# Transformer stage of a four-stage kernel: another order of VectorE's work in a step, maxima taken negated, exponentials waiting head by head

## The diff under test

VectorE's step gets another order. The application of the second norm (lag 5) moves ahead of the maxima. The maxima are taken with negate=True and written to one of two alternating sets of columns, so the negation by its own instruction and its semaphore go; the maxima of row b wait for the exponentials of row b-2. The first residual (lag 4) moves from before the softmax scaling to behind it, the first norm's application (lag 1) behind the second norm's statistics, and the statistics of lag 0 from the end of the step to ahead of the addition of lag 7. ScalarE waits for a head's maxima before that head's exponentials, instead of for all. The other engines' programs are unchanged.

```diff
--- before.py
+++ after.py
@@ -978,8 +978,9 @@
         h2_hi_c = h2_hi_f[:, :].rearrange("p (a n) -> p a n", a=2)
         h2_lo_c = h2_lo_f[:, :].rearrange("p (a n) -> p a n", a=2)
         tiny_c = w_d[:, 512:528].rearrange("p (a n) -> p a n", a=4)
+        top_c = tiny_c[:, 0:2, :]
         LAG_C = 7
-        names_c = ("qk_mm qk v_mm v s_mm:2 mx:2 nm ex:4 rc p:2 pt_mm:2 pt0 pt1 av at wo z1 h_mm:2 hid:2 gl:2 w2 z2 h2hi h2lo")
+        names_c = ("qk_mm qk v_mm v s_mm:2 mx:2 ex:4 rc p:2 pt_mm:2 pt0 pt1 av at wo z1 h_mm:2 hid:2 gl:2 w2 z2 h2hi h2lo")
         w1_hi_ready, w1_lo_ready = sem("w1_hi_ready"), sem("w1_lo_ready")
         S = signals(names_c, batches=2 * B)
         L, L2 = norm_signals(0, batches=2 * B), norm_signals(1, batches=2 * B)
@@ -1100,13 +1101,13 @@
                         .then_inc(S["at"], 1)
                 if s.live(3):
                     b = s.b(3)
-                    act.wait_ge(S["nm"], S.n("nm", b + 1))
                     act.wait_ge(S["pt_mm"], S.n("pt_mm", b * 2))
                     for h in range(2):
+                        act.wait_ge(S["mx"], S.n("mx", b * 2 + h + 1))
                         for t in range(NT):
                             k = h * NT + t
                             nc.scalar.activation(Pc[:, h, t, :], banks[3 + h][:, t * T:(t + 1) * T], ACT.Exp,
-                                                 bias=tiny_c[:, 1, k:k + 1], accum_out=tiny_c[:, 2, k:k + 1])\
+                                                 bias=top_c[:, s.p(3), k:k + 1], accum_out=tiny_c[:, 2, k:k + 1])\
                                 .then_inc(S["ex"], 1)
                 if s.live(2):
                     b, p = s.b(2), s.p(2)
@@ -1162,20 +1163,16 @@
                         dve.wait_ge(w1_hi_ready, l + 1)
                         nc.vector.tensor_tensor(out=w1_lo_c[l], in0=col(PACK_C, pc[l], "w1"),
                                                 in1=w1_hi_c[l].bitcast(fp32), op=ALU.subtract).then_inc(w1_lo_ready, 1)
+                if s.live(5):
+                    norm_apply(dve, L2, 1, s.b(5), s.p(5), Z, row=s.row(5))
                 if s.live(3):
                     b = s.b(3)
-                    dve.wait_ge(S["nm"], S.n("nm", b))
+                    dve.wait_ge(S["ex"], S.n("ex", (b - 1) * 4))
                     for h in range(2):
                         dve.wait_ge(S["s_mm"], S.n("s_mm", b * 2 + h + 1))
-                        nc.vector.reduce_max(tiny_c[:, 0, h * NT:(h + 1) * NT],
-                                             banks[3 + h][:, :].rearrange("p (t n) -> p t n", t=NT), axis=AX)\
-                            .then_inc(S["mx"], 1)
-                    dve.wait_ge(S["mx"], S.n("mx", b * 2 + 2))
-                    dve.wait_ge(S["ex"], S.n("ex", b * 4))
-                    nc.vector.tensor_scalar(tiny_c[:, 1, :], tiny_c[:, 0, :], -1.0, None, ALU.mult)\
-                        .then_inc(S["nm"], 1)
-                if s.live(5):
-                    norm_apply(dve, L2, 1, s.b(5), s.p(5), Z, row=s.row(5))
+                        nc.vector.tensor_reduce(top_c[:, s.p(3), h * NT:(h + 1) * NT],
+                                                banks[3 + h][:, :].rearrange("p (t n) -> p t n", t=NT), AX, ALU.max,
+                                                negate=True).then_inc(S["mx"], 1)
                 if s.live(2):
                     pk = pc[s.layer(2)]
                     b, p = s.b(2), s.p(2)
@@ -1186,12 +1183,6 @@
                                                              scalar=col(PACK_C, pk, bias), in1=tab[:, j, :],
                                                              op0=ALU.add, op1=ALU.mult)
                     ins.then_inc(S["qk"], 1)
-                if s.live(4):
-                    b = s.b(4)
-                    dve.wait_ge(S["wo"], S.n("wo", b + 1))
-                    nc.vector.tensor_tensor(out=Z[:, at(s.row(4)), :, :],
-                                            in0=banks[7][:, 0:T].rearrange("p (a t n) -> p a t n", a=1, t=NT),
-                                            in1=Z[:, at(s.row(4)), :, :], op=ALU.add).then_inc(S["z1"], 1)
                 if s.live(3):
                     b = s.b(3)
                     dve.wait_ge(S["ex"], S.n("ex", b * 4 + 4))
@@ -1204,17 +1195,29 @@
                             ins = nc.vector.tensor_scalar(Pc[:, h, t, :], Pc[:, h, t, :], tiny_c[:, 3, k:k + 1], None,
                                                           ALU.mult)
                         ins.then_inc(S["p"], 1)
-                if s.live(1):
-                    norm_apply(dve, L, 0, s.b(1), s.p(1), Z, row=s.row(1))
+                if s.live(4):
+                    b = s.b(4)
+                    dve.wait_ge(S["wo"], S.n("wo", b + 1))
+                    nc.vector.tensor_tensor(out=Z[:, at(s.row(4)), :, :],
+                                            in0=banks[7][:, 0:T].rearrange("p (a t n) -> p a t n", a=1, t=NT),
+                                            in1=Z[:, at(s.row(4)), :, :], op=ALU.add).then_inc(S["z1"], 1)
                 if s.live(4):
                     dve.wait_ge(S["z1"], S.n("z1", s.b(4) + 1))
                     norm_stats(dve, L2, 1, s.b(4), s.p(4), Z, row=s.row(4))
+                if s.live(1):
+                    norm_apply(dve, L, 0, s.b(1), s.p(1), Z, row=s.row(1))
                 if s.live(5):
                     b, p = s.b(5), s.p(5)
                     dve.wait_ge(S["h2hi"], S.n("h2hi", b + 1))
                     dve.wait_ge(S["h_mm"], S.n("h_mm", (b - 1) * 2))
                     nc.vector.tensor_tensor(out=h2_lo_c[:, p, :], in0=h2T[:, p, :], in1=h2_hi_c[:, p, :].bitcast(fp32),
                                             op=ALU.subtract).then_inc(S["h2lo"], 1)
+                if s.live(0):
+                    if s.layer(0) == 0:
+                        dve.wait_ge(SCZ["z"], SCZ.n("z", s.b(0) + 1))
+                    else:
+                        dve.wait_ge(S["z2"], S.n("z2", s.row(0) + 1))
+                    norm_stats(dve, L, 0, s.b(0), s.p(0), Z, row=s.row(0))
                 if s.live(7):
                     b, p = s.b(7), s.p(7)
                     dve.wait_ge(S["w2"], S.n("w2", b + 1))
@@ -1232,12 +1235,6 @@
                 if s.live(7) and s.layer(7) == 1:
                     dve.wait_ge(S["z2"], S.n("z2", s.b(7) + 1))
                     gate_z(dve, SCX, s.row(7), s.p(7), s.half(7))
-                if s.live(0):
-                    if s.layer(0) == 0:
-                        dve.wait_ge(SCZ["z"], SCZ.n("z", s.b(0) + 1))
-                    else:
-                        dve.wait_ge(S["z2"], S.n("z2", s.row(0) + 1))
-                    norm_stats(dve, L, 0, s.b(0), s.p(0), Z, row=s.row(0))
                 if s.layer(-2) == 0 or s.layer(-1) == 0:
                     modulate_dve(dve, SCZ, LCX, first_layer(s))
             pipeline_of_two_layers(dve, LAG_C, step, lead=2)
```

## What the kernel has to compute

```python
def _layer(x, sinu, ln1_g, ln1_b, ln2_g, ln2_b, wq, bq, wk, bk, wv, bv, wo, w1, b1, w2):
    xl = _ln(x, ln1_g, ln1_b)
    q, k, v = xl @ wq + bq, xl @ wk + bk, xl @ wv + bv      # 2 heads of 64
    # rotary on q and k
    probs = jax.nn.softmax(jnp.einsum('bqhd,bkhd->bhqk', q / math.sqrt(DPH), k), axis=-1)
    att = jnp.einsum('bhqk,bkhd->bqhd', probs, v).reshape(b_, s_, h_)
    x = x + att @ wo
    xl2 = _ln(x, ln2_g, ln2_b)
    hid = xl2 @ w1 + b1
    hid = hid * jax.nn.sigmoid(1.702 * hid)
    return x + hid @ w2
```

## Where the time went without the edit

| | |
|---|---|
| median of 3 runs | 1434.1 us (1430.96 to 1435.7) |
| profiled execution | 1437.04 us, span 1435.1 us |
| busy, share of the span | PE 90%, DVE 72%, ACT 70%, POOL 36% |
| transformer stage | first maximum at 766.2 us, last at 1060.0 us |
| mean granted TensorE clock | 0.96 of full speed |

### Its profile

The page is one execution under the profiler, slowest core; times in us unless marked ns, Lnnn a source line. Parts: engine busy times, 40 slices in busy tenths (PEclk is TensorE's granted clock), DMA queues, the critical chain, the costliest instruction groups (busy, mean ns, idle before and its releaser), DMA issues.

```text
span 1435.1 us, 31473 instructions
## 1 busy us (share of the span) xinstructions
PE 1284.8 (90%) x9376; PEld 1121.4 (78%) x9376; DVE 1040.2 (72%) x3073; ACT 998.6 (70%) x2787; POOL 517.0 (36%) x741
## 2 busy tenths in 40 slices
PE   5999996799999999999976889999985899899997
PEld 3777775699999999999974677887774666678886
DVE  4555554577777777777868889998886788676775
ACT  1222222699999999999964777888873888666665
POOL 1333332153233233332345433222225564144555
PEclk8999996799999999999997999999997999999999
DMA  7000000200000000000000000000000000000001
GB/s 269 2 6 5 5 6 4 114 3 3 4 3 2 4 2 2 2 2 5 3 9 23 14 13 8 2 3 7 6 9 27 19 17 9 2 12 12 23 12 30
DMA packets 23643, 25.21 MB, mean 18 GB/s; under 512 B 2016, under 2 KB 22496, under 8 KB 23152
## 3 DMA queue, kind: packets, MB, share of 16 engines
q1 hardware_dynamic: 23536, 23.91, 5.3%
HBM read 21.70 MB, written 2.20 MB: 17 GB/s over the span
## 4 chain that ended last, share of the span: by engine, by line
PE 28%; DVE 12%; issue 6%; ACT 5%; POOL 1%; DVEq 0%; DMA 0%; POOLq 0%; ACTq 0%
PE bank L263 4%; PE bank L1070 4%; PE bank L264 3%; PE bank L1439 3%; PE bank L265 3%; DVE w_d L1566 2%; PE bank L1003 2%; PE bank L1015 1%; DVE st L290 1%; PE bank L1026 1%; ACT w_a L1457 1%; DVE xn L327 1%; PE bank L335 1%; PE bank L1080 1%; DVE w_d L1170 1%
## 5 line engine op out<-in xcount | busy, mean ns | idle before, releaser
L817 ACT ACTIVATE w_ab<-bank,pb 128x256 f32<-128x256 f32 x512 | 259.4, 507 | 17.2 <-PE bank L265 15.4
L908 DVE TENSOR_TENSOR lo_b<-w_ab,hi_b 128x512 fp32r<-128x512 f32 x256 | 185.5, 725 | 111.0 <-ACT hi_b L818 107.8
L818 ACT ACTIVATE hi_b<-bank,pb 128x256 fp32r<-128x256 f32 x512 | 261.8, 511 | 0.0
L925 POOL TENSOR_TENSOR sT<-sT,w_b 128x256 f32<-128x256 f32 x112 | 103.4, 923 | 259.3 <-DVE w_b L843 259.1
L263 PE MATMUL bank<-xp_hi,w_hi 128*128 128x256 f32 x512 | 167.4, 327 | 6.7 <-ACT hi_b L818 6.0
L311 POOL TENSOR_TENSOR ve<-mv,epsilons 128x2 f32<-128x2 f32 x128 | 34.2, 267 | 325.5 <-DVE mv L294 325.3
L263 PE MATMUL bank<-hi_b,w_hi 128*128 128x256 f32 x512 | 143.3, 280 | 0.3 <-DVE lo_b L908 0.3
L265 PE MATMUL bank<-xp_hi,w_lo 128*128 128x256 f32 x512 | 143.3, 280 | 0.0
L264 PE MATMUL bank<-xp_lo,w_hi 128*128 128x256 f32 x512 | 143.2, 280 | 0.0
L265 PE MATMUL bank<-hi_b,w_lo 128*128 128x256 f32 x512 | 142.9, 279 | 0.0
L264 PE MATMUL bank<-lo_b,w_hi 128*128 128x256 f32 x512 | 142.9, 279 | 0.0
(11 more groups left out here) (246 smaller groups left out, 3764.9 us busy)
## 6 DMA issues: line engine op xcount, KB each, us to landing
pw<-in_pw SPq DMA_DIRECT2D x1, 4096.0 KB, 15.1
gate<-modrow SPq DMA_DIRECT2D x64, 64.0 KB, 2.8
modb<-modrow SPq DMA_DIRECT2D x32, 128.0 KB, 2.9
X<-in_x SPq DMA_DIRECT2D x4, 512.0 KB, 10.8
out<-X SPq DMA_DIRECT2D x8, 256.0 KB, 2.7
pd<-in_pd SPq DMA_DIRECT2D x1, 1993.0 KB, 10.0
pa<-in_pa SPq DMA_DIRECT2D x1, 1921.5 KB, 10.1
pc<-in_pc SPq DMA_DIRECT2D x2, 773.5 KB, 5.1
```

What stands on the lines that cost most here:

```text
L817: nc.scalar.activation(r_b[:, k % 2, x], src, ACT.Relu, bias=bias)
L818: ins = nc.scalar.activation(hi_b[:, k % 4, x], src, ACT.Relu, bias=bias)
L908: nc.vector.tensor_tensor(out=lo_b[:, k % 4, :], in0=r_b[:, k % 2, :], in1=hi_b[:, k % 4, :].bitcast(fp32), op=ALU.subtract).then_inc(SB[" ...
L925: nc.gpsimd.tensor_tensor(out=sT[:, p, :], in0=sT[:, p, :], in1=gated_b[:, e % 2, :], op=ALU.add).then_inc(SB["s"], 1)
```

## On the chip

Run time went up by 0.52%.

The changed kernel takes 1441.2 us (median of 5 runs, 1439.91 to 1443.86) against 1434.1 us before: the ratio is 1.0052, 95% interval 1.0035 to 1.0070. It is slower by 7.1 us.

The account below looks back on a forecast made before the run. The prediction took a ring through nearly full VectorE to bound looped steps, and PE to work without a gap around 945 us. About 3.5 us gained and 1.5 us given back made 1431.5 us, range 1425 to 1437 us.

Parts of the forecast that it names:

- VectorE's round bounds the looped steps: Looped steps with modulation: VectorE almost full, 76.65 of 86 us, in a ring with the MLP's last matmul group and exponentials.
- the sum: Looped step with modulation: -0.46 - 0.24 - 0.32 + 0.74 = -0.28 us a step.
- the 0.24 us wait ahead of the second addition: Looped step: VectorE's idle 0.24 us ahead of the addition should vanish, since statistics now fill it.
- the new wait ahead of the reciprocal: Looped step: VectorE waits 0.74 us for the exponentials in place of 0.32 us, from 2.83 us against 1.29 + 0.8 us.
- the time between maxima and normalisation: Looped step: 0.46 us with the negation, from the maxima's end (834.08) to the normalisation (834.54), should go.
- a looped step gains 0.28 us: Looped steps with modulation: -0.28 us each, discounted to 0.2 us over some 14 to 18 steps, about 3.5 us.
- the written-out steps of the second layer rise from 8.87 to 9.07 us: Around 945 us, without modulation or gating: VectorE's round lengthens with the 0.74 us wait; nine steps give back about 1.5 us.
- the choice of the ring: Around 945 us: the step was taken as VectorE's round, 8.87 - 0.1 - 0.21 - 0.23 + 0.74 = 9.07 us.
- the strongest way to slower: Line 1192's addition, behind the probabilities, releases the last matmul group late: 0.3 us in 32 steps, 1443 us; slower 0.15.
- The final addition of terms: Whole kernel: about 3.5 us gained in looped steps, about 1.5 us given back in nine others, giving 1431.5 us.
- The gain of the maxima: Looped steps: 0.46 us with the negation goes, and exponentials start one head earlier; around 945 us the negation costs only 0.1 us.

## Looking back

### Why the prediction was wrong

The prediction gave 1431.5 us, range 1425 to 1437, and the change measured 1441.2 us against 1434.1 us: a small gain was forecast and a loss of 7.1 us came. The main cause is one move: the first residual addition, which stood ahead of the reciprocal, stands behind the softmax scaling. With this addition alone put back the kernel took 1426.5 us, 14.7 us less; the same move made alone on the kernel before cost 24 us (1457.7 us). In sum, the negated maxima with exponentials head by head take the kernel before to 1419.9 us, the other moves of VectorE's work take it back up to 1426.5 us, and the late addition to 1441.2 us.

Why one addition of 0.42 us costs that much:

- It frees PSUM bank 7. The MLP's second product uses the same bank and waits for it. In the changed kernel the 16 matmuls start 0.09 us after the addition ends, and PE stands idle ahead of them for 0.43 us in the written-out steps, which it had filled before. With the product moved to bank 3, so that it no longer waits for this addition (the scores, which use that bank too, wait for the second addition instead), those steps fell from 9.38 to 8.97 us. The Trainium skill, "PSUM — Partial Sum Buffer", section "PSUM bank collisions raise a hardware error", says to guard PSUM by bank and quadrant, not by address: by that rule the sharing can't be undone by using other columns of the same bank, and no run here tried that.
- It no longer fills the time of the exponentials. In the looped steps VectorE is nearly full; before, the addition ran while the exponentials did, and the reciprocal waited 0.32 or 0.55 us for them by turns; now it waits 0.70 us in every step.

In the looped steps the two work as rings (closed chains of waits, each as long as a step) of nearly equal length, so mending either one gains little there: the place filled with another 0.5 us of work gave 1440.6 us, the bank freed gave 1439.3 us, both gave 1422.7 us.

Point by point:

- That VectorE's round bounds the looped steps held in part: with the bank freed the loop with modulation stayed at 10.49 us, but with only the place filled it stayed at 10.35 us, where VectorE waited for the matmul group. The turn below is the loop's jump back to its start, once in two steps. The terms that the sum named behaved: the negation and the 0.24 us wait ahead of the second addition went, and the new wait ahead of the reciprocal, forecast at 0.74 us, is 0.70 us. They were read in the step with the loop's turn, though; in the other step the time between maxima and normalisation was 0.26 us and not 0.46 us, and the old wait 0.55 us and not 0.32 us.
- That a looped step gains 0.28 us failed. The loop with modulation went from 10.54 to 10.48 us: its step without the turn from 10.46 to 10.23 us, its step with the turn from 10.81 to 11.00 us. The loop with gating went from 9.60 to 9.81 us. The sum put the new place of the second norm's application at nothing. Its two instructions took 0.60 us together in both loops before; now they take about 0.63 us in the step without the turn, 1.02 us in the step with it, and 1.10 us in the gated steps. What sets the long ones apart is GpSimd, which runs a 128x256 operation of its own at that moment. These are rows of the changed kernel, at the turn of the modulated loop, in the gated loop, and in a written-out step behind it:

```profile
853.19 1.02 DVE L327 TENSOR_SCALAR xn<-Z,mv,rs 128x128 f32 x2 [0.46 <-issue]
853.15 0.72 POOL L961 TENSOR_TENSOR Z<-w_d,modb 128x256 f32 x1 [0.19 <-POOL w_d L957]
...
1026.20 0.42 DVE L1246 TENSOR_TENSOR yt<-Z,gate 128x256 f32<-128x256 f32 x1
1026.53 1.10 DVE L327 TENSOR_SCALAR xn<-Z,mv,rs 128x128 f32 x2
1026.82 0.73 POOL L599 TENSOR_TENSOR X<-X,yt 128x256 f32 x1 [2.28 <-DVE yt L1246]
...
1055.63 1.01 DVE L327 TENSOR_SCALAR xn<-Z,mv,rs 128x128 f32<-128x128 f32 x2
1055.79 0.77 POOL L599 TENSOR_TENSOR X<-X,yt 128x256 f32<-128x256 f32 x1 [2.02 <-DVE yt L1246]
```

  At the turn the application ends at 854.21 us, 0.34 us (one of its two instructions) behind GpSimd's end at 853.87 us. In the gated loop VectorE's gating product releases GpSimd's addition (line 599), and the application, which the new order put right behind that product, runs into it; before, the statistics stood there, and they kept their 0.28 us. The loop isn't the reason: the third pair is from a written-out step, and so is a long application of the kernel before (885.80 us, 1.10 us, with GpSimd's line 961 at 885.84 us). No run moved GpSimd's work, so this cause is read from the traces and not shown by an experiment. The 0.46 us of idle time at the turn is mostly old: 0.35 us stood there before, ahead of the maxima.
- That the written-out steps of the second layer rise from 8.87 to 9.07 us, because VectorE's round with the new wait gets that long, was mis-sized: 9.38 us were measured. This is the step of the forecast that failed for the main part of the loss: the choice of the ring. The forecast counted VectorE's own instructions and did not walk the ring that leaves VectorE: matmul group, PE's queue, ScalarE's copy of the attention output, exponentials, reciprocal, scaling, addition, matmul group, 9.38 us in all. It also took the exponentials to start at the first maximum. In these steps they start right behind ScalarE's copy (941.19 after 940.82 us), long after the first head's maxima, which begin at 939.83 us and take half of 1.29 us. The Trainium skill, "PSUM — Partial Sum Buffer", section "Engine vs sequencer instructions", calls ScalarE's queue a strict FIFO; the trace agrees (the copy of line 1100 starts at 940.82 us, the exponential behind it in program order at 941.19 us, though its maxima were there before).
- That the late addition releases the last matmul group, and could make 1443 us, was named as the strongest way to slower, with 0.15 for slower in all. The mechanism came true in the main, but that its time was within 2 us is luck: the estimate took 0.3 us in each of 32 steps, where the steps changed by -0.06 us in the loop with modulation, +0.52 us in the written-out steps and +0.21 us in the loop with gating, and it did not count the larger gain of the maxima that stood against it. In the changed kernel VectorE's second addition doesn't wait for the group either; PE is what stands idle. The chance was too small: the trace of before had the numbers for it. The reciprocal and the scaling, behind which the addition moved, take 0.21 + 1.06 us, and in the written-out steps PE had no gap into which a later release could have fallen.
- The final addition of terms was loose: nine steps of 0.2 us are 1.8 us and not 1.5, and 1434.1 - 3.5 + 1.5 is 1432.1 us and not 1431.5. Neither changes the outcome.
- The gain of the maxima was underrated. Alone they bring 13.7 us (1419.9 us), with steps of 10.03 us (modulation), 8.72 us (written out) and 9.05 us (gating), since in the old order VectorE still has 2.9 us of work after the first maximum begins, and the reciprocal waits for nothing. The new wait of 0.70 us belongs to the moves and not to the earlier exponentials: with the addition put back 0.37 us of it stayed, since the second norm's application too had left its place between the maxima and the reciprocal.

What stays open: with the addition in its old place, the other moves (the second norm's application ahead of the maxima, the first norm's behind the statistics, the statistics ahead of the second addition) still cost 6.6 us, 1426.5 against 1419.9 us. About 2 us lie in the gated loop (9.30 against 9.05 us in 8 steps), where the application runs into GpSimd's addition (1.10 us in place of 0.60 us). Another 3.9 us lie in the fill (46.1 against 42.2 us); four applications there overlap GpSimd's modulation and are 2.5 us longer in all. No run separated the moves.

### What to carry to other kernels

When an operation moves on an engine's queue, list who waits for its semaphore, and walk each ring that passes through it over all engines until it closes; a release of a shared PSUM bank is such a wait, even where no data flow. An operation that stands ahead of a wait and doesn't need it fills it there, and behind the wait it lengthens that engine's round. When moving an operation, look also at what another engine does at its new place. When undoing one suspected cost gains nothing, undo two together before dropping them: here 0.6 and 1.9 us alone were 18.5 us together.

### What the runs showed of the hardware

VectorE and GpSimd hold each other up when certain operations of theirs meet. VectorE's two TENSOR_SCALAR instructions of 128x128 f32 (line 327, SBUF to SBUF) take 0.57 to 0.64 us together in 57 cases of the changed kernel up to 1079 us. In 19 cases they take 1.00 to 1.55 us, and in each of these a 128x256 TENSOR_TENSOR of GpSimd starts between 0.07 us ahead of and 0.30 us behind their start; it starts so in none of the 57. It works the other way too: GpSimd's 128x2 power (line 314) takes 0.70 us in the written-out steps before (944.32 us) and 1.01 and 1.10 us after (936.63 and 938.13 us), where VectorE's lines 1213 and 1232 run beside it.

Taking a maximum negated costs no time of its own: two of 128x512 from PSUM took 1.25 to 1.29 us before, and 1.27 to 1.29 us with negate=True.
